# Moved row sums and query matmuls in the second cross attention, a projection bias on GpSimd, and value projections placed later in self attention

### What is the reference?

```python
# layer 0, cross attention: 16 heads of 16; only the last projection is touched
out = attended @ Wo + b_o           # rows get b_v before this projection
x = x + out
# layer 0, self attention: 16 heads of 16, causal, 32 rows a batch
k, q, v = split(layernorm(x) @ W_kqv.T)
x = x + softmax(mask(q k^T / 16 + alibi)) @ v
# layer 0, experts (top 8): y = sum over the 8 chosen experts of weight * expert(x)
x = x + y
# layer 1, cross attention: 16 heads of 64, keys of 257 context rows + 32 latent rows
l = layer_norm(layernorm(x), g2, b2)
c = layer_norm(ctx, g1, b1)
q = l @ Wq;  k, v = split(concat([c, l]) @ Wkv)
w = softmax(q k^T / 8);  x = x + (w @ v) @ Wo
```

### Which lines change?

- `self_attention`: the value projection of a tile is split from `project` and put behind `attend` on TensorE.
- `project_rows`: the output bias is spread to 128 partitions by a DMA and added to `X` by GpSimd ahead of VectorE's addition, in place of a matmul with a row of ones; four buffers for two; two tiles are turned ahead.
- Second cross attention, VectorE: the sum of eight rows is cut into two halves of rows and two halves of columns, spread over sub-steps 0 and 1; the addition and the statistics follow in sub-steps 2. The centring and the gain are two operations in place of three. `keys_low(1)` goes behind the first `take_turned` of sub-step 3.
- ScalarE: `latent_high` moves from the end of the tile to sub-step 0, `take_latents`, `take_queries`, `keys_high` go earlier or later as shown. GpSimd gathers the first half of the rows one tile earlier, in sub-step 3. The stores of the latents' parts are split from the store of the rows.
- TensorE: `turn_latents` and `queries` go between the scores of groups 2 and 3, and `head_outputs` alternates between two heads.

```diff
 # self_attention, TensorE
                     last.then_inc(S["q_made"], 1)
+
+                def project_values(t):
                     pe.wait_ge(S["q_copied"], t + 1)
                     for b in range(BPT):
...
                     if 1 <= j:
                         attend(j - 1)
                     if j + 3 < TILES:
+                        project_values(j + 3)
+                    if j + 3 < TILES:
                         score(j + 3)
 # project_rows
+    AHEAD, NB = 2, 4
...
             def _(pool):
-                nc.gpsimd.memset(ones[:, :], 1.0).then_inc(ones_ready, 1)
+                pool.wait_ge(bias_loaded, 16)
+                for t in range(TILES):
+                    nc.gpsimd.tensor_tensor(X[:, t, :], X[:, t, :], b_out[:, :], ALU.add).then_inc(biased, 1)
...
-                turn(0)
+                for t in range(AHEAD):
+                    turn(t)
+                pe.wait_ge(loaded, 32)
                 for t in range(TILES):
-                    if t + 1 < TILES:
-                        turn(t + 1)
+                    if t + AHEAD < TILES:
+                        turn(t + AHEAD)
                     pe.wait_ge(copied, KT * (t + 1))
-                    if t >= 2:
-                        pe.wait_ge(added, t - 1)
-                    nc.tensor.matmul(ps_y[t % 2][:, 0:D], ones[:, :], b_out[:, :], start=True, stop=False)
+                    if t >= NB:
+                        pe.wait_ge(added, t - NB + 1)
                     for c in range(KT):
-                        last = nc.tensor.matmul(ps_y[t % 2][:, 0:D], rows_t[t % 2][:, c, :], w[:, c, :],
-                                                start=False, stop=(c == KT - 1))
+                        last = nc.tensor.matmul(ps_y[t % NB][:, 0:D], rows_t[t % NB][:, c, :], w[:, c, :],
+                                                start=(c == 0), stop=(c == KT - 1))
...
                     dve.wait_ge(made, t + 1)
+                    dve.wait_ge(biased, t + 1)
 # second cross attention, GpSimd, sub-step k
-                        if k == 0 and not last:
+                        if k == 1 and not last:
                             latent_low(i + 1)
-                        if k < 2 and two_ahead(i):
-                            collect(i + 2, range(4 * k, 4 * k + 4))
-                        if k == 2 and two_ahead(i):
+                        if k == 0 and two_ahead(i):
+                            collect(i + 2, range(TOP0 // 2, TOP0))
+                        if k == 3 and two_ahead(i):
                             latent_root(i + 2)
+                        if k == 3 and three_ahead(i):
+                            collect(i + 3, range(TOP0 // 2))
 # TensorE
-                    for h in range(HEADS):
-                        half = slice(64 * (h % 2), 64 * (h % 2) + 64)
+                    for m in range(CH):
                         for c in range(KT):
...
+                            for odd in range(2):
+                                half = slice(64 * odd, 64 * odd + 64)
+                                h = 2 * m + odd
...
                         score(nt, i, n2, n4, (2,))
+                        if k == 0 and not last:
+                            turn_latents(i + 1)
+                        if k == 1 and not last:
+                            queries(i + 1, False)
                         attend(t, i, k, 0, 1)
                         score(nt, i, n2, n4, (3,))
...
                         attend(t, i, k, 0, 2)
-                        if k == 0 and not last:
-                            turn_latents(i + 1)
-                        if k == 1 and not last:
-                            queries(i + 1, False)
 # ScalarE
                         scale(nt, n2, 0)
+                        if k == 1 and not last:
+                            take_queries(i + 1)
                         exp(nt, n2, (3,))
-                        scale(nt, n2, 1)
+                        if k == 0 and not last:
+                            take_latents(i + 1)
                         if k == 2 and not last:
                             keys_high(i + 1, 0)
+                        scale(nt, n2, 1)
                         if k == 0 and not last:
-                            take_latents(i + 1)
-                        if k == 1 and not last:
-                            take_queries(i + 1)
+                            latent_high(i + 1)
                         take_z(t, k)
-                        if k == 2 and not last:
-                            keys_high(i + 1, 1)
                     k = BPT - 1
                     t, nt = i * BPT + k, i * BPT + (k + 1)
                     take_turned(t, 0)
+                    if not last:
+                        keys_high(i + 1, 1)
                     take_turned(t, 1)
...
-                    if two_ahead(i):
-                        latent_high(i + 2)
 # VectorE
+                def half_sum(t, half, h):
+                    cols = slice(h * (D // 2), (h + 1) * (D // 2))
+                    if h == 0:
+                        dve.wait_ge(S["collected_b" if half else "collected_a"], t * 64 + 64)
+                    if half == 0:
+                        v.tensor_reduce(picked[:, TOP0, cols], picked[:, 0:TOP0 // 2, cols].rearrange("p k d -> p d k"), AX.X, ALU.add
+                                        ).then_inc(S["part_summed"], 1)
+                    else:
+                        if h == 0:
+                            dve.wait_ge(S["part_summed"], t * 2 + 2)
+                        v.tensor_reduce(total[:, cols], picked[:, TOP0 // 2:, cols].rearrange("p k d -> p d k"), AX.X, ALU.add
+                                        ).then_inc(S["combined"], 1)
...
                         take_turned(t, 2)
+                        if k < 2 and two_ahead(i):
+                            half_sum(i + 2, k, 0)
+                        if k == 2 and two_ahead(i):
+                            add_rows(i + 2)
                         maxima(nt, n2, (2,))
                         invert(nt, n2, 0)
+                        if k < 2 and two_ahead(i):
+                            half_sum(i + 2, k, 1)
+                        if k == 2 and two_ahead(i):
+                            count_rows(i + 2)
                         maxima(nt, n2, (3,))
                         invert(nt, n2, 1)
+                        if k == 2:
+                            ahead_measure(i, k, last)
                         if k == 2 and not last:
                             keys_low(i + 1, 0)
+                        if k == 2 and two_ahead(i):
+                            aggregate_rows(i + 2)
                         take_z(t, k)
-                        ahead_measure(i, k, last)
-                        if k == 2 and not last:
-                            keys_low(i + 1, 1)
                         if k == 2 and two_ahead(i):
-                            combine(i + 2)
+                            shift_rows(i + 2)
+                        if k < 2:
+                            ahead_measure(i, k, last)
                     k = BPT - 1
                     t, nt = i * BPT + k, i * BPT + (k + 1)
                     take_turned(t, 0)
+                    if not last:
+                        keys_low(i + 1, 1)
                     take_turned(t, 1)
```

More of the change, by code:

```diff
@@ L1169, in project_rows @@
         b_in = sp.sb("b_in", [P, KT])
[L1170 to L1176, removed]
+        b_out = sp.sb("b_out", [P, D])
+        rows_t = [sp.sb(f"rows_t{s}", [P, KT, P]) for s in range(NB)]
+        ps_t = [sp.ps(f"ps_t{s}", [P, BANK]) for s in range(NB)]
+        ps_y = [sp.ps(f"ps_y{s}", [P, BANK]) for s in range(NB)]
+        loaded, bias_loaded, biased, turned, copied, made, added = (
+            sp.sem(n) for n in ("loaded", "bias_loaded", "biased", "turned", "copied", "made", "added"))
         with sp.block() as block:
@@ L1189, in _ @@
             @block.tensor
             def _(pe):
-                pe.wait_ge(loaded, 48)
-                pe.wait_ge(ones_ready, 1)
                 def turn(t):
-                    if t >= 2:
-                        pe.wait_ge(copied, KT * (t - 1))
+                    if t >= NB:
+                        pe.wait_ge(copied, KT * (t - NB + 1))
                     for c in range(KT):
-                        last = nc.tensor.transpose(ps_t[t % 2][:, c * P:(c + 1) * P], rows[:, t, c * P:(c + 1) * P], ident[:, :])
+                        last = nc.tensor.transpose(ps_t[t % NB][:, c * P:(c + 1) * P], rows[:, t, c * P:(c + 1) * P], ident[:, :])
@@ L1215, in _ @@
             def _(act):
-                act.wait_ge(loaded, 48)
+                act.wait_ge(loaded, 32)
                 for t in range(TILES):
                     act.wait_ge(turned, t + 1)
-                    if t >= 2:
-                        act.wait_ge(made, t - 1)
+                    if t >= NB:
+                        act.wait_ge(made, t - NB + 1)
                     for c in range(KT):
```

(72 more changed lines are left out.)

12 lines of the change are left out of this document (6 added, 6 removed).

### What did one profiled run look like?

How to read it: one execution, slowest core, us unless ns; L and a number is a source line. 1 busy time by engine, 2 the same in 40 slices (tenths; PEclk the granted TensorE clock), 3 DMA queues, 4 the chain that set the end, 5 groups by cost and what they waited for, 6 DMA issues and landing times. The chain is left out here.

```text
span 3550.6 us, 62941 instructions
## 1 busy us (share of the span) xinstructions
PE 2941.8 (83%) x20103; PEld 2379.6 (67%) x20103; DVE 2011.9 (57%) x4231; ACT 1700.0 (48%) x3898; POOL 1112.0 (31%) x1038
## 2 busy tenths in 40 slices
PE   5999999762499999388888888889659895896998
PEld 3999997552266666377767767768338744775887
DVE  2555553476533333466666665565358837865776
ACT  3666664330122222265655655656357736752332
POOL 2111110002233332443443533433037806750110
PEclk8999998785699999699999999999869997997999
DMA  1111110001366664311111111110000000000001
GB/s 49 33 33 33 33 33 15 13 5 36 111 199 199 199 197 159 124 56 40 52 51 43 60 40 45 58 45 25 26 0 1 1 0 1 1 1 23 23 22 33
DMA packets 114771, 187.69 MB, mean 53 GB/s; under 512 B 21267, under 2 KB 75734, under 8 KB 114022
## 3 DMA queue, kind: packets, MB, share of 16 engines
q1 hardware_dynamic: 95316, 129.14, 11.6%
q0 software_dynamic: 15360, 48.25, 4.9%
q10 hardware_dynamic: 3986, 8.83, 0.7%
HBM read 147.40 MB, written 38.70 MB: 52 GB/s over the span
## 5 line engine op out<-in xcount | busy, mean ns | idle before, releaser
L2542 POOL TENSOR_TENSOR mamba_scan_inp<-mamba_dtu,mamba_scan_b_all 128x512 f32<-128x512 f32 x256 | 319.8, 1274 | 104.0 <-ACT mamba_scan_b_all L2559 50.7
L2667 DVE TENSOR_TENSOR_SCAN mamba_scan_h<-mamba_scan_dec,mamba_scan_inp 128x512 f32<-128x512 f32 x256 | 298.1, 1207 | 30.0 <-ACT mamba_scan_dec L2566 27.2
L1821 PE MATMUL cross_ps_s<-cross_kv_t,cross_q_keys 128*128 128x290 f32 x1536 | 254.6, 307 | 24.4 <-ACT cross_kv_t L2001 18.0
L711 POOL DMA_INDIRECT chosen_rows<-table,top_slots x192 | 181.7, 946 | 283.3 <-DVE chosen_y L821 242.2
L1821 PEld LDWEIGHTS cross_ps_s<-cross_kv_t,cross_q_keys 128*128 128x128 f32 x1536 | 221.1, 191 | 58.2 <-issue 21.9
L1855 PE MATMUL cross_ps_z<-cross_probs_t,cross_kv 128*128 128x512 f32 x768 | 234.2, 434 | 0.0
L361 PE MATMUL moe_experts_pair<-moe_experts_x,moe_experts_wgu 128*128 128x512 f32 x816 | 200.0, 394 | 15.6 <-POOL moe_experts_wd L337 15.6
L2566 ACT ACTIVATE mamba_scan_dec<-mamba_dt,mamba_decay 128x496 f32<-128x496 f32 x256 | 173.3, 679 | 80.1 <-DVE mamba_scan_h L2667 80.1
L1311 POOL TENSOR_TENSOR cross_in_q_own<-cross_Q,cross_in_own 128x512 f32<-128x512 f32 x64 | 67.1, 1049 | 432.1 <-DVE cross_in_q L1506 432.0
L821 DVE TENSOR_SCALAR chosen_y<-chosen_ps_y,chosen_rows 128x256 f32<-128x256 f32 x192 | 81.1, 478 | 208.9 <-PE chosen_ps_y L751 208.9
L2612 PE MATMUL mamba_scan_ps_y<-ident,mamba_scan_weighed 128*128 128x128 f32 x1536 | 196.7, 279 | 0.0
(11 more groups left out here) (333 smaller groups left out, 7055.8 us busy)
## 6 DMA issues: line engine op xcount, KB each, us to landing
chosen_wgu<-in_L_ffn_up SPq DMA_DIRECT2D x64, 384.0 KB, 3.7
y_rows<-chosen_y SPq DMA_DIRECT2D x64, 384.0 KB, 2.5
cross_in_ctx_t<-in_ctx_t SPq DMA_DIRECT2D x64, 257.0 KB, 2.7
cross_raw<-in_ctx SPq DMA_DIRECT2D x64, 256.0 KB, 2.9
cross_kv_tail<-tail_parts SPq DMA_DIRECT2D x64, 99.0 KB
chosen_wd<-in_L_ffn_down SPq DMA_DIRECT2D x64, 96.0 KB
tail_parts<-cross_latent_parts SPq DMA_DIRECT2D x48, 128.0 KB
moe_experts_wgu<-in_L_ffn_up SPq DMA_DIRECT2D x17, 256.0 KB, 2.6
```

What stands on the lines that cost most here:

```text
L711: nc.gpsimd.indirect_dma_start(rows[e % 4][:, r, :], None, table[:, :], bass.IndirectOffsetOnAxis(ap=slots[:, e, r:r + 1], axis=0)).then_i ...
L1821: last = nc.tensor.matmul(ps_s[:, g % 2, 0:COLS], q_keys[a][:, c, s4, g * P:(g + 1) * P], kv_t[s2][b][:, c, :], start=(c == 0 and a + b == 0),
L2542: nc.gpsimd.tensor_tensor(inp[c][:, :], dtu[:, c, q * NQ:(q + 1) * NQ], b_all[s][:, :], ALU.mult).then_inc(fed, 1)
L2667: v.tensor_tensor_scan(h[s][c][:, :], dec[c % 2][:, :], inp[c][:, :], 0.0, ALU.mult, ALU.add).then_inc(scanned, 1)
```

### How long did it take before?

| what | value |
|---|---|
| median of three runs | 3553.95 us |
| profiled execution: its own time | 3552.36 us |
| profiled execution: span | 3550.6 us |
| busy in the span: TensorE, VectorE, ScalarE, GpSimd | 2941.8, 2011.9, 1700.0, 1112.0 us |
| 620 to 670 us (projection, then a norm): TensorE busy, granted clock | 35.18 us, 0.57 |
| 670 to 775 us (self attention): TensorE, VectorE busy, granted clock | 78.20, 78.99 us, 0.96 |
| 1520 to 2450 us (second cross attention): TensorE, VectorE, ScalarE, GpSimd busy | 788.98, 579.18, 549.19, 381.94 us |
| same stretch: granted clock | 0.94 |
| sum of eight gathered rows (L2130), mean of one | 3.580 us |
| queries of one tile (L1878): 32 records of 128 columns | 3.73 us |

### What happened to the run time?

The edit saved 4.0% of the run time.

The changed kernel takes 3416.28 us (median of four runs, 3409.33 to 3417.24), against 3553.94 us before. The ratio is 0.9604, with a 95% interval from 0.9585 to 0.9622: 137.7 us less. The profiled execution took 3415.43 us, its span is 3413.7 us.

A forecast was written before the change was run, and what follows sets the result against it. TensorE was taken to set the pace in all three changed stages. Gains of 100 us (second cross attention), 20 (output projection) and 13 (self attention) sum to 133 us, so 3554 - 133 = 3421 us, range 3380 to 3465.

The forecast's parts named there:

- The gap in the second cross attention: Second cross attention: moving the sum removes most of a 9.2 us hole per tile; net 7.2 us x 14 = 100 us.
- About 2 us of the gap: Second cross attention: about 2 us of the hole stays, as keys_high precedes a scale and key copies run in series.
- the place of the queries: Second cross attention: the 1.15 us wait for the latents' copy goes; the sum's quarters delay the maxima about as much.
- Two heads side by side: Second cross attention, head outputs: no gain; 64 records of 128 columns take 3.77 us, 32 full-width query records 3.73 us.
- The output projection: First cross attention's output projection: without the bias matmul and with four buffers, 20 us gained.
- about 1.9 us a tile: First cross attention's output projection: saving per tile, from 3.2 us a tile at a low clock.
- Self attention: Self attention: 21.2 us of waiting for the query copy can be filled; VectorE, 79 us busy of 105, allows some 13.
- The way to the other side: Second cross attention: late gather blocks VectorE, delaying maxima; some 10 us in 14 tiles, about 3570 us; slower given 0.02.

### Why was the prediction right in its sum and wrong in one of its terms?

The change was predicted at 3421 us (3380 to 3465) and measured at 3416.28 us, faster by 137.7 us where 133 were forecast. The main cause is the one that was named: in the second cross attention VectorE no longer sums the eight gathered rows of a tile in one block just ahead of the subtraction that TensorE waits for. With the sums alone put back there the kernel took 3482.36 us, 66.1 us more; with the sums and the second half of the keys' copies (`keys_high(1)`, `keys_low(1)`) put back, 3503.56 us, 87.3 us more. In the first of these runs the sum, still cut in four as in the second, takes 4.37 us where the old one took 3.58 us, so up to some 11 us of each figure (0.8 us in 14 tiles, an estimate) are not the old block. The second largest part is the bias matmul of the output projection, 37 us. But the sum was this close partly by luck: two terms were too small, by 19.5 and 17.3 us, and one had the wrong sign, by 28.2 us.

**The gap in the second cross attention: 100 us forecast, 119.5 us measured.** The reason held: the idle time of 7.25 us before the third block of transposes went to 0.17 us, and the matmuls behind it from 2.91 to 1.98 us. Two sizes were off. About 2 us of the gap were expected to stay, for copies that still run in series; 0.17 us stayed there, and what else was left is, but for one wait of 5.4 us, mostly in short waits (14.8 us in 29, 9.4 us in 16). And the place of the queries was counted as even against the delay by the sum's pieces. With `turn_latents` and `queries` put back behind the scores the layer took 11.9 us more, and the wait for the latents' copy was 30.4 us for 5.0 us. The likely reason is that between the scores of groups 2 and 3 the 3.73 us of query matmuls keep TensorE busy while VectorE and ScalarE work. When the sums and the keys' copies were both put back, 29.9 us of the layer's gain stayed. They are waits: 120.5 us in all for 150.2 us in the kernel before, of which the latents' copy is 17.4 us and the key copy 9.9 us. Some 18 us of them are not assigned to one edit.

**Two heads side by side (the matmuls of two heads in turns in `head_outputs`): nothing forecast.** Right: 3.71 us for 3.77 us a tile.

**The output projection: 20 us forecast, 37.3 us measured.** That the bias matmuls should go was right, and their removal is the whole of it: with them back and four buffers the projection took 56.1 us, with two buffers and no bias matmul 18.6 us. The mis-sized term was "about 1.9 us a tile", which took the clock of the kernel before for given; the 3.2 us a tile that it started from left out the transposes, as VectorE's additions lie 3.58 us apart. With the bias matmul put back the granted clock is 0.50 of full speed (1.2 GHz) over all 57 us, although records of TensorE cover 56.71 of them. Without it the clock is at 0.50 for the first two tiles, whose additions lie 2.13 us apart, and at 1.00 (2.4 GHz) from the fourth tile on, 6 us after the first matmul, where a tile takes 1.08 us. So, by an estimate, the matmul's own time was 3.58 - 2.13 = 1.45 us a tile or 23 us in 16, near the 20 us forecast, and the other 14 us are the clock.

A one-row bias matmul does not by itself bring a high clock down. The projection of a later layer, which the diff does not touch, has the same pair of one-row and 128x256 matmuls; the row below, from the changed kernel, covers four of its tiles, at a clock of 1.00. The projection that was changed is entered at 0.50 in either kernel. What then keeps the clock down in its old stream was not tested.

```profile
2729.00:2736.00 7.00, 7.00 (x26) 4.06 (x26) 1.34 (x4) 1.01 (x1) 0.00 (x0) 1.00 0.00 0
```

The Trainium skill (Perfetto Trace Analysis, Matmul Optimizations) says that "the matmul engine dynamically scales power based on utilization". The gap in the second cross attention agrees with it: 1.00 in the 7 us before it, 0.50 in the 3.7 us after it. In the old projection the share of busy time that the profile shows, 56.57 of 58 us, did not tell the clock, which was 0.50.

**Self attention: 13 us gained forecast, 15.2 us lost.** This is the step that failed: that the 21.2 us of waiting for the query copy can be filled, and that VectorE, 79 us busy of 105, leaves room for 13 us of gain. The wait was filled, 21.2 to 3.3 us, and the layer grew from 114.2 to 129.4 us. With the value projection alone put back into `project` the layer took 113.3 us, and the kernel 3390.84 us, 25.4 us less than the whole change. The busy shares hid a loop: VectorE's probabilities, then on TensorE `turn`, `attend` and `score`, then VectorE's `shift`. Ahead of `turn` TensorE has to wait for VectorE's probabilities, 2 us a tile in the new order (32.8 us in 16). In the old order the wait for the query copy and the value projection (1.15 us) stood in that time; in the new one it stands inside the loop, and VectorE waits 30.5 us for the scores where it waited 9.7 us. A part of that, which was not separated, is six stalls of 0.43 to 1.52 us, 5.9 us in all, in which no semaphore was waited for and which the old order does not have.

**The way to the other side** was a late gather that holds up the maxima, for some 10 us a tile. (Its 3570 us do not follow from that: 3421 us and 10 us in 14 tiles are 3561 us.) The late gather happens: VectorE waits 35.0 us in 14 tiles for the second half of the gathered rows, in sub-step 1. But TensorE makes the queries meanwhile, and little of it is seen there. TensorE's wait for the scaled probabilities of the next batch is 9.4 us in 16 times, and 1.9 us with the sums put back in sub-step 2. So about 7.5 us of it may be due to the late gather and to the sums in sub-steps 0 and 1, which were not separated.

### What carries over to other kernels?

Long work of a helper engine should not stand in one block ahead of a short operation that the main engine waits for: cut it and lay the pieces where that engine has slack, and count the clock that a gap costs as well as the gap (here 0.50 behind it, where it was 1.00). Before filling a wait of the main engine, follow the loop that it is part of; if the engine is let go again only by another engine, the wait is slack, and work moved out of it lands on the loop. If a stretch runs at half clock, take the clock as one of the things that the change can alter, and not as a constant of the stage.

### What did the hardware show that was not expected?

- A stream of transposes, one-row bias matmuls (1x256, 128 columns of weights) and 128x256 matmuls stays at a granted clock of 0.50 for 57 us while TensorE's records cover 56.57 of 58 us; the same stream without the one-row matmuls reaches 1.00. In the projection of a later layer, one-row matmuls of the same shape take 0.43 us (median of 32) at a clock of 1.00.
- The addition of the gathered sum to `X` takes 0.76 us (median of 16) where it took 0.43 us. It now runs beside a GpSimd operation of 1.29 us; before, GpSimd was idle there.

```profile
1731.20 1.29 POOL L1748 TENSOR_TENSOR cross_kv<-cross_kv,cross_affine 128x512 f32<-128x512 f32 x1 [0.56 <-DVE cross_kv L2219]
```

```profile
1732.01 0.76 DVE L2161 TENSOR_TENSOR X<-X,cross_total 128x256 f32 x1
```

The Trainium skill (SBUF — State Buffer, SBUF: two separate sides) says that a VectorE operation with two SBUF inputs and a GpSimd operation that reads SBUF lock each other out of one pair of ports. The longer addition agrees in direction; its size is not compared, as the trace's times for GpSimd are rough. With the sums put back in sub-step 2 it takes 0.43 us (median) again, at another time in the tile; that GpSimd is the cause was not tested further.
- Four quarter sums take 1.06 + 1.06 + 1.29 + 1.29 = 4.70 us where the whole took 3.58 us. The split cost VectorE 1.1 us a tile, and the place repaid it: with the four sums in a row ahead of the subtraction the layer was 66.5 us longer, 4.75 us for each of 14 tiles.
